# GpSimd's rounding of eight experts' weights, cut in four pieces of a row instead of two

### Which function is being tuned?

```python
def mxfp8_qdq(x):                      # BLOCK = 32
    xb = x.reshape(shp[:-1] + (shp[-1] // BLOCK, BLOCK))
    amax = jnp.max(jnp.abs(xb), axis=-1, keepdims=True)
    exp = jnp.floor(jnp.log2(jnp.where(amax > 0, amax, 1.0)))
    scale = jnp.exp2(jnp.clip(exp - E4M3_MAX_POW2, -127.0, 127.0))
    q = jnp.clip(xb / scale, -E4M3_MAX, E4M3_MAX).astype(jnp.float8_e4m3fn)
    return (q.astype(x.dtype) * scale).reshape(shp)
...
w13q = mxfp8_qdq(w13)
w2q = mxfp8_qdq(w2)
...
# a cross-attention, 16 heads
scores = jnp.einsum('bhtd,bhsd->bhts', q, k) / scale
attn = jax.nn.softmax(scores, axis=-1)
out = jnp.einsum('bhts,bhsd->bhtd', attn, v)
```

### Which lines change?

The number of pieces that GpSimd cuts a row into goes from 2 to 4: each of its instructions of the rounding, but for the one on the 48 block exponents, is replaced by two on 384 elements. The semaphores `w_scaled` and `w_coded` count pieces, and the waits on them count four per expert. The order of the operations, and where GpSimd waits for its own results, stay. VectorE's instructions are the same.

```diff
--- before.py
+++ after.py
@@ -2966,48 +2966,51 @@
 
 def expert_rounds(k, dve, w, e):
 
-    dve.wait_ge(k.g.w_scaled, 2 * e + 2)
+    dve.wait_ge(k.g.w_scaled, PIECES * (e + 1))
     if e:
-        dve.wait_ge(k.g.w_coded, 2 * e)
+        dve.wait_ge(k.g.w_coded, PIECES * e)
     k.nc.vector.tensor_scalar(w.round[:].bitcast(I32), raw_expert(k, e).bitcast(I32), EXPONENT, None, ALU.bitwise_and)\
         .then_inc(k.g.w_bits, 1)
 
 
+PIECES = 4
+
+
 def experts_pool(k, pool, w, first):
 
     nc, g = k.nc, k.g
     chain = Chain(pool, g.pool_chain, k.pool_n)
-    half = WE // 2
-    blocks = half // BLK
+    piece = WE // PIECES
+    blocks = piece // BLK
 
     def parts(ap):
-        return [ap[:, j * half:(j + 1) * half] for j in range(2)]
+        return [ap[:, j * piece:(j + 1) * piece] for j in range(PIECES)]
 
     def in_blocks(ap):
         return ap.rearrange("p (n k) -> p n k", k=BLK)
 
     for e in range(first, first + FE // 2):
         y, r, coded = parts(raw_expert(k, e)), parts(w.round[:]), parts(coded_expert(k, e))
-        ex = [w.exp[:, e % 4, j * blocks:(j + 1) * blocks] for j in range(2)]
-        inv = [w.inv[:, e % 4, j * blocks:(j + 1) * blocks] for j in range(2)]
+        ex = [w.exp[:, e % 4, j * blocks:(j + 1) * blocks] for j in range(PIECES)]
+        inv = [w.inv[:, e % 4, j * blocks:(j + 1) * blocks] for j in range(PIECES)]
         pool.wait_ge(g.w_exp, 2 * e + 2)
         chain(nc.gpsimd.tensor_tensor(w.inv[:, e % 4:e % 4 + 1, :].bitcast(I32), bits_of(k, 1, [P, 1, WE // BLK]),
                                       w.exp[:, e % 4:e % 4 + 1, :].bitcast(I32), ALU.subtract))
-        for j in range(2):
+        for j in range(PIECES):
             nc.gpsimd.tensor_tensor(in_blocks(y[j]), in_blocks(y[j]), each_block(inv[j]), ALU.mult)\
                 .then_inc(g.w_scaled, 1)
         pool.wait_ge(g.w_bits, e + 1)
-        for j in range(2):
+        for j in range(PIECES):
             nc.gpsimd.tensor_scalar(y[j], y[j], E4M3_TOP, -E4M3_TOP, ALU.min, ALU.max)
             last = nc.gpsimd.tensor_scalar(r[j], r[j], E4M3_LOW, ROUND, ALU.max, ALU.mult)
         chain(last)
-        for j in range(2):
+        for j in range(PIECES):
             last = nc.gpsimd.tensor_tensor(y[j], y[j], r[j], ALU.add)
         chain(last)
-        for j in range(2):
+        for j in range(PIECES):
             last = nc.gpsimd.tensor_tensor(y[j], y[j], r[j], ALU.subtract)
         chain(last)
-        for j in range(2):
+        for j in range(PIECES):
             nc.gpsimd.tensor_tensor(in_blocks(coded[j]), in_blocks(y[j]), each_block(ex[j]), ALU.mult)\
                 .then_inc(g.w_coded, 1)
     k.pool_n = chain.n
@@ -3017,7 +3020,7 @@
 
     k.turned = k.arena[own][:, TURNED:TURNED + FE * WE // 2].bitcast(BF16).rearrange("p (e j q) -> p e j q", e=FE, q=P)
     for e in range(FE):
-        sp.wait_ge(k.g.w_coded, 2 * e + 2)
+        sp.wait_ge(k.g.w_coded, PIECES * (e + 1))
         sp.dma_start_transpose(k.turned[:, e, :, :], coded_expert(k, e)).then_inc(k.g.w_turned, 16)
```

### What did one profiled run look like?

The page is one execution under the profiler, slowest core; times in us unless marked ns, Lnnn a source line. Parts: engine busy times, 40 slices in busy tenths (PEclk is TensorE's granted clock), DMA queues, the critical chain, the costliest instruction groups (busy, mean ns, idle before and its releaser), DMA issues. The chain is left out here.

```text
span 1406.5 us, 25870 instructions
## 1 busy us (share of the span) xinstructions
PE 1231.5 (88%) x10035; PEld 846.6 (60%) x10035; DVE 1088.9 (77%) x2028; ACT 916.2 (65%) x1283; POOL 304.7 (22%) x235
## 2 busy tenths in 40 slices
PE   7999998478879888876989999978898899999987
PEld 3677776353335555555756766765685567666654
DVE  6877885686888999837488898955796798899564
ACT  5877775635667877732267777745695767677664
POOL 3000000001241110000006164250362063452400
PEclk9999999889999999988999999999999999999999
DMA  7999997001008999984169998950662889889700
GB/s 281 178 189 184 179 180 137 18 27 71 1 13 155 193 197 192 200 170 118 55 115 196 175 198 172 174 144 0 208 201 90 149 165 176 171 168 169 141 8 8
DMA packets 548587, 195.77 MB, mean 139 GB/s; under 512 B 534913, under 2 KB 535297, under 8 KB 546945
## 3 DMA queue, kind: packets, MB, share of 16 engines
q1 hardware_dynamic: 548480, 194.35, 69.0%
HBM read 59.83 MB, written 0.26 MB: 43 GB/s over the span
## 5 line engine op out<-in xcount | busy, mean ns | idle before, releaser
L729 DVE SCALAR_TENSOR_TENSOR arena<-L_xattn_sm,L_xattn_rr,arena 128x1024 f16<-128x1024 f32 x192 | 279.0, 1494 | 9.4 <-ACT arena L599 9.4
L460 PE MATMUL ps<-ctxT,L_xattn_qk 128*128 128x512 f16 x1152 | 265.5, 380 | 0.8 <-DVE L_xattn_mx L711 0.5
L584 ACT ACTIVATE L_xattn_sm<-L_xattn_sm,L_xattn_mx 128x2048 f32<-128x2048 f32 x96 | 192.2, 2002 | 78.9 <-DVE L_xattn_mx L711 78.1
L599 ACT ACTIVATE arena<-L_xattn_sm,L_xattn_rr 128x1024 f16<-128x1024 f32 x192 | 210.1, 1141 | 5.2
L474 PE MATMUL ps<-arena,ctx 128*128 128x128 f16 x2976 | 186.0, 222 | 18.4 <-DMA arena<-arena 18.3
L474 PEld LDWEIGHTS ps<-arena,ctx 128*128 128x128 f16 x2976 | 174.5, 99 | 33.1 <-DMA arena<-arena 22.6
L460 PEld LDWEIGHTS ps<-ctxT,L_xattn_qk 128*128 128x128 f16 x1152 | 111.1, 98 | 126.3 <-issue 3.2
L711 DVE CUSTOM_DVE_ANT_0 L_xattn_sm<-ps,L_xattn_bias 128x1024 f32<-128x1024 f32 x96 | 117.2, 1221 | 65.7 <-issue 65.4
L711 DVE CUSTOM_DVE_ANT_0 L_xattn_sm<-ps,L_xattn_bias,L_xattn_mx 128x1024 f32<-128x1024 f32 x96 | 123.2, 1284 | 1.0 <-issue 0.4
L484 PEld LDWEIGHTS ps<-arena,ctx 128*128 128x128 f16 x1488 | 90.8, 98 | 17.1
L484 PE MATMUL ps<-arena,ctx 128*128 128x128 f16 x1488 | 98.3, 219 | 0.0
(11 more groups left out here) (541 smaller groups left out, 2107.0 us busy)
## 6 DMA issues: line engine op xcount, KB each, us to landing
L_ffn_ring<-in_L_ffn_experts SPq DMA_DIRECT2D x34, 384.0 KB, 3.8
arena<-in_L_xattn_w SPq DMA_DIRECT2D x36, 320.0 KB, 4.0
arena<-in_L_ffn_experts SPq DMA_DIRECT2D x8, 768.0 KB, 8.7
arena<-in_L_xattn_w SPq DMA_DIRECT2D x6, 640.0 KB, 10.3
arena<-arena SPq DMA_TRANSPOSE x193, 4.5
arena<-in_L_ffn_codes SPq DMA_DIRECT2D x1, 3072.0 KB, 11.4
arena<-in_L_ffn_scales SPq DMA_DIRECT2D x8, 384.0 KB, 22.9
arena<-in_L_attn_w SPq DMA_DIRECT2D x1, 2163.0 KB, 19.2
```

What stands on the lines that cost most here:

```text
L460: last = nc.tensor.matmul(ps[:, at, :], qk[:, h // 2, qp, h % 2, b * P:(b + 1) * P], k.ctxT[:, cp, b, at * 512:(at + 1) * 512], start=(a = ...
L584: nc.scalar.activation(sm[:, u % 2, :], sm[:, u % 2, :], ACT.Exp, bias=mx[:, u % 2, 1:2], scale=-1.0, accum_out=rs[:, u % 2:u % 2 + 1]).th ...
L599: nc.scalar.mul(pp[:, u % 2, 0, at], sm[:, u % 2, at], rr[:, u % 2:u % 2 + 1]).then_inc(s.p_high, 1)
L729: nc.vector.scalar_tensor_tensor(pp[:, u % 2, 1, at], sm[:, u % 2, at], rr[:, u % 2:u % 2 + 1], pp[:, u % 2, 0, at], ALU.mult, ALU.subtrac ...
```

### How long did it take before?

| | |
|---|---|
| median of 3 runs | 1417.43 us (1414.89 to 1417.97) |
| the profiled execution's own time, and its span | 1408.27 us, 1406.5 us |
| busy: TensorE / VectorE / ScalarE / GpSimd | 1231.5 / 1088.9 / 916.2 / 304.7 us |
| GpSimd instructions in the span | 235 |
| L729 (VectorE, low part), all cross-attentions of this kind | x192, 1494 ns each |

### Faster or slower?

The kernel needs nearly the same time, 0.41% less.

| | before | after |
|---|---|---|
| median, us | 1417.14 (7 runs, 1414.89 to 1419.47) | 1412.60 (7 runs, 1410.53 to 1416.42) |
| ratio | | 0.9959, 95% interval 0.9945 to 0.9973 |
| profiled execution's own time, us | 1408.27 | 1414.32 |
| L729, x192: busy us, mean ns | 279.0, 1494 | 255.0, 1369 |
| GpSimd busy us, instructions | 304.7, 235 | 329.3, 331 |

The kernel is 4.5 us faster. The profiled execution of before was a quick one and that of after a slow one for its kernel, and 9 us of difference lie ahead of layer 6, in code that the change doesn't touch. So the two are compared layer by layer, and iteration by iteration where the granted clock is full. In the kernel before, layer 6 lies from 692.4 to 934.3 us of the span and layer 9 from 1073.1 to 1317.4.

A forecast was written before the change was run, and what follows sets the result against it. VectorE and GpSimd taking turns by whole instructions were held to leave TensorE about 2.0 us per expert open. A gain of 1.2 us times eight experts, 9 to 10 us, less 1 us for added instructions, gave 1409 us, range 1402 to 1417.

The forecast's parts named there:

- The main cause: In cross-attention layers where GpSimd rounds, VectorE's L729 and GpSimd each wait for the other's whole instruction; VectorE loses 4.6 us per expert.
- VectorE's share: Shorter waits of L729 beside GpSimd's rounding free 1.4 + 0.3 = 1.7 us of VectorE per expert.
- the pair of 5.56 us: Pair of L729 on VectorE while GpSimd adds and scales: should become about 2.48 + 2 x 0.85 = 4.2 us.
- the pair of 4.01 us: Another pair of L729 on VectorE held up by GpSimd: should become about 3.7 us.
- What reaches TensorE: About 70% of VectorE's freed 1.7 us reaches TensorE: 1.2 us, times eight experts, 9 to 10 us.
- the price of 96 more instructions: GpSimd's fixed costs stretch disturbed time by perhaps 1 us per expert, sometimes catching one more L729; 1 us off in all.
- The rival of the prediction: GpSimd finishes later, meets a fourth L729 pair per expert, total waiting unchanged: 1421 us; slower by over 0.2%, chance 0.06.

### Why was the prediction right in direction and range, with a gain of half the size?

- **The main cause, right.** VectorE's L729, which writes the low part of the probabilities, and GpSimd's rounding hold each other up for whole instructions (but for one operation of GpSimd, told below). A pair of L729 takes 2.48 us by itself; one L729 issued just after a half-row add of 1.81 us took 2.81. With quarter rows an add takes 0.97 us, and L729's total falls from 279.0 to 255.0 us, 3.0 us per expert. By length of the piece the total is 293.8 us with whole rows, 279.0 with halves, 255.0 with quarters, and the time follows: 1449.45, 1417.14 and 1412.60 us. With the middle steps of the rounding left out, so that GpSimd only scales each row and scales it back, L729 took 244.0 us and the kernel 1400.20.

- The Trainium skill, "SBUF — State Buffer", section "Who interferes with whom", says that a VectorE instruction with two inputs in SBUF contends with a GpSimd instruction that reads SBUF, and that one with at most one, outside its two-port modes, doesn't. The traces agree: L729 reads two tensors in SBUF and is held up, and L711, which adds the mask and reads PSUM and SBUF, takes 1.22 and 1.28 us, to within 0.01, beside GpSimd's rounding, before and after.

- **VectorE's share, mis-sized, too low, and in part by luck.** The prediction freed 1.7 us of VectorE per expert, by a shorter wait wherever L729 meets an add or its like: the pair of 5.56 us was to take 4.2 and the pair of 4.01 us 3.7. It was 3.0 us per expert, 3.4 in a full iteration and 1.7 in the last one of a layer. The pair of 4.01 us came out as forecast, at 3.5 to 3.8. The pair of 5.56 us came down to 2.65 in every full iteration, because it doesn't meet the adds any more. With quarters GpSimd's clip and multiply, which come first, end 1.15 us later; the adds now begin 10.5 us after VectorE hands over the exponent bits (L2972), and the pair is issued at 9.1, ahead of them, where both came at 9.4 to 9.5 before. So 2.9 of the 3.4 us hang on an order that the prediction didn't look at, and shorter waits alone would have given 1.4 of them by its own sum. No run keeps the length and moves the pieces, so how much is length and how much is place stays open.

- **What reaches TensorE: the product near, both factors off.** Forecast were 70% of 1.7 us, 1.2 us in each of eight iterations. The six full iterations fell by 1.46 us (55.66 to 54.20 on average at full clock), 43% of the 3.4 us that VectorE was given. TensorE then is busy for 53.0 to 53.9 us in the iterations of 54.0, and leaving most of the rounding out brought the average only to 53.74. The two last iterations gained nothing. From L2972 to the last sum of the layer (L794) they took 19.5 and 20.0 us before, 19.6 and 20.2 after, and 19.7 and 20.3 with the middle steps left out, so L729 doesn't set that path; VectorE's last wait for TensorE there grew from 1.24 to 3.08 us.

- **The step that failed: the price of 96 more instructions, put at 1 us in all.** It was 4.3 us. GpSimd's instructions cost about 0.15 to 0.2 us each beyond their elements: the clip takes 0.83 us for a half row and 0.51 for a quarter, the add or subtract 1.79 and 0.97 by itself. In a last iteration GpSimd's chain behind L2972 grew from 19.6 to 22.1 us. The prediction took that for time off the path, which it is in six iterations. In the last iteration of layers 6 and 9 it is on the path, because the next layer begins only when GpSimd has left this one. Before, GpSimd ended with VectorE's last sum, to within 0.5 us, so nearly all of its growth lengthened the layer. The gap between the last sum and the next layer went from 0.96 to 3.20 us and from 0.53 to 2.56 us, 4.3 us together.

- **Sum.** Six times 1.46 us less 4.3 is 4.5 us, and 4.5 were measured; that it meets to a tenth is chance, as the interval of the measured gain runs from 3.8 to 7.8 us, and the trace of the kernel after has 1.0 us more in the last iteration of layer 6, ahead of L2972, that neither its layer 9 nor the trace with quarters in the last experts alone shows. The loss was shown from both sides. With quarters in the first three experts of each layer and halves in the last, the kernel took 1406.38 us (ratio 0.9928, interval 0.9906 to 0.9950), and the gap at the end of layer 6 was 0.95 us again. With quarters in the last expert of each layer alone it took 1423.40 us (1.0042, interval 1.0017 to 1.0066), slower than the halves, with a gap of 3.16.

- **The rival of the prediction came half true.** It said that GpSimd, finishing later, would meet a fourth pair of L729 in each expert and that the total wait would stay, for 1421 us. The fourth pair was held up in four of the six full iterations, for 3.07 to 3.17 us instead of 2.48. But the total fell: behind L2972 all pairs of the eight experts together waited 36.6 us before and 12.6 after.

### What carries over to other kernels?

Where VectorE and a helper engine lock each other out by whole instructions, the length of the helper's instruction bounds the price of each meeting; cut it as far as its fixed cost allows, but only where the critical engine is still held up. Look also at which instructions will meet afterwards: pieces that are shorter or cost more in all begin at other times, and here that moved more than the shorter wait. Before lengthening an engine that is "off the path" (22% busy here), look where it ends against the others in each stage: at the end of a block even a nearly idle engine can be the last one out. A gain and a loss of one change that lie in different stages can often be had apart, as here by choosing the pieces per expert.

### What did the runs show of the hardware that wasn't expected?

- GpSimd's two constant operations on the same shape differ by more than three times: min and max (the clip) 0.83 us for 128x768, max and multiply (by the rounding constant) 2.78 us.

- That multiply doesn't hold VectorE up to its end. With half rows it ran from 807.11 to 809.88 us, and an L729 issued at 808.74 took 1.28 us, as it does by itself. With whole rows it ran from 815.76 to 821.13, and the L729 of 816.75 took 4.15 us; if its own 1.24 came last, it was let go at about 819.7, some 1.5 us before the multiply's end. With quarter rows (1.49 us each) a pair issued at 822.51, 0.12 us after the start of one, took 2.65 us, 0.17 over its own 2.48. The adds show none of this: a half-row add ended at 816.37 and the L729 beside it at 817.45, 1.1 us later. Why the two kinds differ wasn't tried.

- The second iteration of layer 6 stays at 55.1 to 55.4 us in every kernel with quarters, and without the middle steps too, while the third takes 53.3 to 54.0. The DMA engines were busy for all of it (share 1.03 to 1.04, 192 GB/s, beside 0.90 to 0.92 in the third), and TensorE waited 1.4 us there for a transpose; that the DMA engines limit it was not tried by itself, and one row speaks against it: the second iteration of layer 9, without the middle steps, has a share of 1.03 as well and takes 53.32 us.
